# Modulation by column groups and selection products in the preamble, and a separate order of work for the last tile

### What is the reference?

```python
mod = jax.nn.silu(c) @ w_adaln + b_adaln
sh_msa, sc_msa, g_msa, sh_mlp, sc_mlp, g_mlp = jnp.split(mod, 6, axis=-1)
h = _modulate(_ln(x), sh_msa, sc_msa)
qkv = (h @ w_qkv + b_qkv).reshape(B, N, 3, nh, hd).transpose(2, 0, 3, 1, 4)
q, k, v = (qkv[0], qkv[1], qkv[2])
attn = jax.nn.softmax(jnp.einsum('bhqd,bhkd->bhqk', q, k) * hd ** (-0.5), axis=-1)
o = jnp.einsum('bhqk,bhkd->bhqd', attn, v).transpose(0, 2, 1, 3).reshape(B, N, C)
x = x + g_msa[:, None, :] * (o @ w_proj + b_proj)
xn = _modulate(_ln(x), sh_mlp, sc_mlp)
xf = xn.reshape(-1, C)
gate_logits = xf @ w_gate
topk_logits, topk_idx = jax.lax.top_k(gate_logits, TOP_K)
gates = jax.nn.softmax(topk_logits, axis=-1)
cw = jnp.sum(jax.nn.one_hot(topk_idx, NUM_EXPERTS, dtype=xf.dtype) * gates[..., None], axis=1)
hmid = jax.nn.gelu(jnp.einsum('tc,ech->eth', xf, w1) + b1[:, None, :], approximate=True)
eo = jnp.einsum('eth,ehc->etc', hmid, w2) + b2[:, None, :]
moe = jnp.einsum('te,etc->tc', cw, eo).reshape(B, N, C)
return x + g_mlp[:, None, :] * moe
```

### Which lines change?

In the preamble the modulation weights are loaded in two column parts: four of the six vectors first, then the first chunk of x, then the other two vectors. The product puts each vector into a partition group of 32 of its own in one PSUM bank, and a row of ones in the weights adds the 1 to the scales. For tiles 0 and 1, four products with a 0/1 matrix cut from the identity copy shift and scale to the 128 partitions in PSUM, and DVE normalises these two tiles from there; GpSimd normalises tiles 2 and 3 from the transfers through DRAM. ScalarE makes the high parts of the attention's weights, DVE the low ones. The second part of the modulation product stands ahead of the first query and key product.

At the end, the first expert's w1 is split in pieces, on ScalarE in periods 9, 11 and 13 and on DVE after periods 11, 13 and 14. Period 15 has an order of its own on DVE and ScalarE. GpSimd handles the last tile's inverse deviation before it sends the rows of tiles 12 and 13, and it waits for the last two sends together.

The diff, cut to its core:

```diff
-        assert 9 * C + KT * B <= TPC * 3 * C
+        assert 9 * C + KT * B <= TPC * 3 * C and 4 * B == P
         mods2_flat = mods2[:].rearrange("p i k c -> p (i k c)")
-        mod_sb = mods2_flat[0:B, 0:6 * C]
+        mod_sb = mods2_flat[:, 0:2 * C].rearrange("p (h c) -> p h c", c=C)
+        tile_of = mods2_flat[0:2 * B, 2 * C:2 * C + 2 * P].rearrange("b (i s n) -> b i s n", i=2, s=SEQS)
...
         @block.sync
         def _(sp):
             sp.dma_start(c_sb[:, 0, :], cond).then_inc(ld_c, 16)
+            def load_ada(half):
+                cols = slice(MOD_A * C * half, MOD_A * C + 2 * C * half)
+                sp.dma_start(w_ada_sb[:, 0:KF, cols],
+                             w_ada[0:KF * P, cols].rearrange("(k p) n -> p k n", p=P)).then_inc(ld_ada[half], 16)
+                sp.dma_start(w_ada_sb[0:CR, KF, cols], rows_rep(w_ada)[:, cols]).then_inc(ld_ada[half], 16)
+                sp.dma_start(w_ada_sb[CR:CR + 1, KF, cols], b_ada[cols].unsqueeze(0)).then_inc(ld_ada[half], 16)
+            sp.wait_ge(ada_ones, 1)
+            load_ada(0)
             sp.dma_start(x_sb[:, 0:TPC, :], x_v[:, 0:TPC, :]).then_inc(ld_x0, 16)
-            sp.dma_start(w_ada_sb[:, 0:KF, :],
-                         w_ada[0:KF * P, :].rearrange("(k p) n -> p k n", p=P)).then_inc(ld_ada, 16)
-            sp.dma_start(w_ada_sb[0:CR, KF, :], rows_rep(w_ada)).then_inc(ld_ada, 16)
-            sp.dma_start(w_ada_sb[CR:CR + 1, KF, :], b_ada.unsqueeze(0)).then_inc(ld_ada, 16)
+            load_ada(1)
             for c in range(1, NT // TPC):
                 sp.dma_start(x_sb[:, TPC * c:TPC * (c + 1), :],
                              x_v[:, TPC * c:TPC * (c + 1), :]).then_inc(ld_x, 16)
...
             def send_modulation(half):
                 sp.wait_ge(mod_ready, half + 1)
-                cols = slice(2 * MODN * half, 2 * MODN * (half + 1))
-                sp.dma_start(mods_dram[:, cols], mod_sb[:, cols]).then_inc(mods_out, 16)
+                cols = slice(MOD_A * C * half, MOD_A * C + 2 * C * half)
+                n = B * (2 if half else MOD_A)
+                sp.dma_start(mods_dram[:, cols].rearrange("b (k c) -> k b c", c=C),
+                             mod_sb[0:n, half, :]).then_inc(mods_out, 16)
                 sp.wait_ge(mods_out, 16 * (half + 1))
...
             send_modulation(0)
-            spread_mods1(0)
             spread_mods1(1)
+            spread_mods1(2)
             send_modulation(1)
+            sp.wait_ge(y1_other, 2)
             for u in range(2):
                 spread_mods2(u)
             for u in range(2):
                 spread_gates(u)
             for u in range(2, NP + 3):
-                if u < NP:
+                if 2 < u < NP:
                     spread_mods1(u)
...
             rstd1(slice(0, TPC), 1, 4)
             pool.wait_ge(rstd1_ready, 1)
-            norm1(0)
-            norm1(1)
+            norm1(2)
+            norm1(3)
...
-                if select_period(sent) < t or (select_period(sent) == t and t % 2 == 1):
+                if select_period(sent) <= t < NT - 1 and t % 2 == 1:
                     send_rows(sent)
                     sent += 1
             inverse_spread(NT - 1)
-            while landed < NP:
-                if sent == landed:
-                    send_rows(sent)
-                    sent += 1
+            while landed < sent:
                 rows_landed(landed)
                 landed += 1
+            while sent < NP:
+                send_rows(sent)
+                sent += 1
+            pool.wait_ge(rows_out, ROWS_OUT * NP)
+            pool.sem_inc(rows_sent, NP - landed)
...
         @block.scalar
         def _(act):
+            act.dma_start(wg[:, 0:KF, :], w_gate[0:KF * P, :].rearrange("(k p) n -> p k n", p=P)).then_inc(ld_small, 16)
+            act.dma_start(wg[0:CR, KF, :], rows_rep(w_gate)).then_inc(ld_small, 16)
             load_split(act, wqkv_raw, w_qkv, b_qkv, ld_qkv)
             act.wait_ge(ld_c, 16)
             nc.scalar.activation(c_sb[:, 1, :], c_sb[:, 0, :], ACT.Exp, scale=-1.0).then_inc(e_ready, 1)
-            act.dma_start(wg[:, 0:KF, :], w_gate[0:KF * P, :].rearrange("(k p) n -> p k n", p=P)).then_inc(ld_small, 16)
-            act.dma_start(wg[0:CR, KF, :], rows_rep(w_gate)).then_inc(ld_small, 16)
             load_split(act, wp_raw, w_proj, b_proj, ld_wp)
             for e in range(E):
                 act.dma_start(b2_b[:, e, :], b2[e, :].partition_broadcast(P)).then_inc(ld_b2, 16)
             def copy(dst, src):
                 return nc.scalar.activation(dst, src, ACT.Copy)
+            def weight_hi(dst, raw, s):
+                for k in range(KF):
+                    copy(dst(k, slice(0, P)), raw(k, slice(0, P)))
+                copy(dst(REST, slice(0, KB)), raw(KF, slice(0, KB))).then_inc(s, 1)
...
+            def first_w1_hi(part):
+                wait_apart(act, ld_w1, SPLIT_LD)
+                if part < KF:
+                    last = copy(w1f[0][:, part], w1_raw[:, part])
+                    if part == KF - 1:
+                        last.then_inc(w1hi, 1)
+                else:
+                    copy(w1f[0][0:KB, REST], w1_raw[0:KB, KF]).then_inc(w1hi, 1)
...
             evict = {"T1": evict_x, "QK": evict_qk, "V": evict_v, "OT": evict_o}
+            act.wait_ge(ld_qkv, SPLIT_LD)
+            act.wait_ge(pads_ready, 2)
+            weight_hi(*qk_parts, wqk_hi)
+            weight_hi(*v_parts, wv_hi)
             act.wait_ge(gw_done, 1)
             copy(gate_w[:], ps[:, 0:E, 0:C]).then_inc(gw_ready, 1)
             for kind, n in FIRST:
                 evict[kind](n)
+            act.wait_ge(ld_wp, SPLIT_LD)
+            weight_hi(*p_parts, wp_hi)
             chosen = 0
             for t in range(NT):
                 softmax(t)
-                if t == NT - 2:
-                    w1_hi(0)
+                if t in (NT - 7, NT - 5, NT - 3):
+                    first_w1_hi((t - NT + 7) // 2)
                 if t == NT - 1:
+                    sum_logits(t - 2)
                     w2_hi(0)
                 routed = select_period(chosen) == t
                 first, *others = [job for job in own_jobs(t) if job[0] in evict]
                 evict[first[0]](first[1])
-                if t >= 2:
+                if 2 <= t < NT - 1:
                     sum_logits(t - 2)
+                if t == NT - 1:
+                    sum_logits(t - 1)
...
-            sum_logits(NT - 2)
             sum_logits(NT - 1)
...
+            def weight_lo(dst, raw, s):
                 for k in range(KF):
                     V.tensor_tensor(dst(LO + k, slice(0, P)), raw(k, slice(0, P)), dst(k, slice(0, P)), ALU.subtract)
                 lo = slice(2 * CR, RB + 1)
                 V.tensor_tensor(dst(REST, lo), raw(KF, lo), dst(REST, lo), ALU.subtract).then_inc(s, 1)
-            V.memset(sT[CR:CR + 1, KF, :], 1.0).then_inc(ident_ready, 1)
+            V.memset(w_ada_sb[CR:CR + 2, KF, :], 0.0).then_inc(dve_chain, 1)
+            V.memset(sT[CR:CR + 2, KF, :], 1.0).then_inc(ident_ready, 1)
+            chain[0] += 1
+            dve.wait_ge(dve_chain, chain[0])
+            V.memset(w_ada_sb[CR:CR + 2, KF, SC_A * C:SC_A * C + C], 1.0)
+            V.memset(w_ada_sb[CR:CR + 2, KF, SC_M * C:SC_M * C + C], 1.0).then_inc(ada_ones, 1)
+            dve.wait_ge(ident_ready, 2)
+            for kind in range(2):
+                rows = slice(B * kind, B * (kind + 1))
+                last = V.tensor_copy(tile_of[rows], ident[rows, B * kind:B * kind + 2 * SEQS].rearrange(
+                    "b (i s) -> b i s", s=SEQS).unsqueeze(3).broadcast_to([B, 2, SEQS, N]))
+            last.then_inc(tile_ready, 1)
...
             def modulation(half):
                 dve.wait_ge(mod_done, half + 1)
-                cols = slice(2 * MODN * half, 2 * MODN * (half + 1))
-                link(V.tensor_copy(mod_sb[:, cols].rearrange("b (g n) -> b g n", n=MODN),
-                                   ps[0:B, 4 + 2 * half:6 + 2 * half, 0:MODN]))
-                scale = mod_sb[:, (SC_A, SC_M)[half]:(SC_A, SC_M)[half] + C]
-                V.tensor_scalar(scale, scale, 1.0, None, ALU.add).then_inc(mod_ready, 1)
-            dve.wait_ge(ld_x0, 16)
-            stats1(range(TPC))
-            dve.wait_ge(ld_qkv, SPLIT_LD)
-            dve.wait_ge(pads_ready, 2)
-            qk_raw = wqkv_raw[:, :, 0:2 * C].rearrange("p k (h d) -> p k h d", d=HD)
-            split_weight(lambda s, r: wqk[r, s, :, 0:HD], lambda k, r: qk_raw[r, k], wqk_ready)
-            modulation(0)
-            split_weight(lambda s, r: wv[r, s, :], lambda k, r: wqkv_raw[r, k, 2 * C:3 * C], wv_ready)
-            modulation(1)
-            dve.wait_ge(pads_made, 1)
-            dve.wait_ge(consts_ready, 8)
+                n = B * (2 if half else MOD_A)
+                V.tensor_copy(mod_sb[0:n, half, :], ps[0:n, 4 + 2 * half, 0:C]).then_inc(mod_ready, 1)
+            def norm1(t):
+                y = y1[:, t, 0:C]
```

(113 more changed lines are left out.)

### Where does the old version spend its time?

One profiled execution on the slowest core, in us unless ns is written; L12 is line 12 of the kernel. 1 busy time (PEld: TensorE's weight loads), 2 busy tenths in 40 slices (PEclk: granted clock), 3 DMA queues, 4 the chain that ended last, 5 costly groups with the idle time before them and its releaser, 6 DMA issues.

```text
span 559.5 us, 15444 instructions
## 1 busy us (share of the span) xinstructions
PE 471.2 (84%) x5568; PEld 442.1 (79%) x5568; DVE 333.3 (60%) x836; ACT 252.8 (45%) x576; POOL 199.8 (36%) x232
## 2 busy tenths in 40 slices
PE   0857989979898899661499998989999999999990
PEld 0137978878797799551499998979999999999990
DVE  5463397748768677867647653575674454455451
ACT  1014445444464536351377543757574444444440
POOL 7056033463654724213422432123343332223321
PEclk9958899869897969855599998999999999999996
DMA  8786105842523235165458644265333222223220
GB/s 285 231 181 131 46 2 119 297 112 105 136 101 87 96 88 168 64 223 164 176 176 287 223 113 122 83 195 172 91 91 90 77 70 65 69 85 91 79 75 7
DMA packets 36468, 71.00 MB, mean 127 GB/s; under 512 B 4203, under 2 KB 24813, under 8 KB 36410
## 3 DMA queue, kind: packets, MB, share of 16 engines
q1 hardware_dynamic: 28802, 47.94, 30.7%
q0 software_dynamic: 5872, 20.06, 9.7%
q10 hardware_dynamic: 1736, 2.23, 1.3%
HBM read 49.27 MB, written 21.68 MB: 127 GB/s over the span
## 4 chain that ended last, share of the span: by engine, by line
PE 60%; issue 14%; POOL 9%; DVE 7%; DMA 6%; SPq 2%; ACT 1%; DVEq 0%; POOLq 0%
PE ps L1402 21%; PE ps L1415 21%; PE ps L1179 9%; POOL rows_scratch L592 5%; PE ps L1320 5%; DMA w_ada_sb<-in_L_cond_b_adaln_dram 2%; PE ps L1204 2%; DMA rows_scratch<-pad_rows 2%; POOL y L571 1%; PE ps L1197 1%; PE ps L1306 1%; POOL y L572 1%; POOL y L573 1%; DMA mods<-mods_scratch 1%; PE ps L1205 1%
## 5 line engine op out<-in xcount | busy, mean ns | idle before, releaser
L1402 PE MATMUL ps<-xT,w1s 128*128 128x256 f32 (+1 forms) x1071 | 133.6, 287 | 8.9 <-issue 4.5
L1402 PEld LDWEIGHTS ps<-xT,w1s 128*128 128x128 f32 (+1 forms) x1071 | 131.9, 196 | 9.8 <-issue 5.0
L1415 PE MATMUL ps<-w2s,hs 128*128 128x288 f32 x918 | 126.9, 297 | 0.0
L1415 PEld LDWEIGHTS ps<-w2s,hs 128*128 128x128 f32 x918 | 122.5, 188 | 1.0 <-DVE hs L1130 0.7
L648 POOL DMA_INDIRECT out_dram<-y_out,item_to x34 | 39.9, 1175 | 161.3 <-DVE y_out L1149 139.8
L1130 DVE TENSOR_TENSOR hs<-h,hs 128x512 fp32r<-128x512 f32 (+1 forms) x85 | 52.5, 637 | 59.5 <-ACT hs L787 59.4
L786 ACT ACT_TABLE_LOAD x17 | 21.8, 1283 | 109.7 <-PE ps L1402 109.7
L1179 PE MATMUL ps<-h,wqk 128*128 128x256 f32 (+1 forms) x448 | 64.0, 298 | 1.5 <-DVE h L899 1.5
L592 POOL DMA_INDIRECT rows_scratch<-y,places x32 | 36.8, 1149 | 71.4 <-issue 70.4
L1179 PEld LDWEIGHTS ps<-h,wqk 128*128 128x128 f32 (+1 forms) x448 | 59.1, 202 | 3.0 <-issue 1.9
L786 ACT ACTIVATE h<-ps 128x512 f32<-128x512 f32 (+1 forms) x85 | 47.6, 560 | 16.2 <-PE ps L1402 8.6
(11 more groups left out here) (178 smaller groups left out, 653.9 us busy)
## 6 DMA issues: line engine op xcount, KB each, us to landing
mods<-mods_scratch SPq DMA_DIRECT2D x16, 432.0 KB, 5.9
xr<-rows_scratch SPq DMA_DIRECT2D x18, 360.0 KB, 3.4
w_raw<-in_L_cond_w_dram SPq DMA_DIRECT2D x4, 1296.0 KB, 7.9
item_g<-rows_scratch SPq DMA_DIRECT2D x17, 288.0 KB, 4.4
mods<-mods_scratch SPq DMA_DIRECT2D x16, 288.0 KB, 5.6
w_raw<-in_L_cond_w_dram SPq DMA_DIRECT2D x4, 1152.0 KB
rows_scratch<-pad_rows SPq DMA_DIRECT2D x5, 648.0 KB, 8.1
x_sb<-in_x_dram SPq DMA_DIRECT2D x4, 576.0 KB, 15.3
```

The lines of the kernel that those rows point to most:

```text
L1402: last = M(unit_slot(j), w1s[e % 2][rows, a, j, :], xT[rows, b, :], start=(k == 0), stop=(k == len(PAIRS) - 1))
L1415: last = M(ps[:, 4 + i, 0:C], hs[:, a, j, rows], w2s[e % 2][:, b, j, :], start=(j == 0 and k == 0), stop=(j == HJ - 1 and k == 2))
```

### What were the times without the change?

| what | value |
|---|---|
| median of 3 runs | 564.41 us (558.23 to 565.24) |
| the profiled execution's own time | 561.27 us |
| its span | 559.5 us |
| TensorE matmul busy | 471.2 us (84%) |
| VectorE (DVE) busy | 333.3 us (60%) |
| ScalarE (ACT) busy | 252.8 us (45%) |
| GpSimd (POOL) busy | 199.8 us (36%) |
| mean granted TensorE clock | 0.894 of full speed |
| TensorE busy, 25 to 38 us | 6.13 of 13 us |
| TensorE busy, 56 to 220 us | 149.81 of 164 us |
| TensorE busy, 240 to 275 us | 10.48 of 35 us |
| TensorE busy, 275 to 559.5 us | 265.63 of 284.5 us |

### What did the forecast say?

The prediction took TensorE to be starved in the preamble and tail, and to bound the periods and experts: 564.4 - 12 - 7 + 1, about 546 us, 8 times in 10 between 538 and 554.

### Did it help?

New time over old: 0.968, so faster.

The changed kernel took 542.84 us (median of 4 executions, 541.2 to 545.72) and the kernel before 561.32 us beside it (556.92 to 565.24). The ratio is 0.968, with a 95% interval of 0.958 to 0.978: it is faster, by 18.5 us between the medians. The profiled execution took 542.55 us.

The account below looks back on a forecast made before the run.

Parts of the forecast that it names:

- 12 from the preamble: Preamble: the first query and key product comes at about 27 to 28 us instead of 39.75, 12 us less.
- 7 from the tail: End of the attention: both waits go, so the experts start about 7 us earlier relative to the attention.
- 1 given back: Periods: the pieces of w1's split, now inside them, may give back 1 us.
- The first query and key product at 27 to 28 us: Preamble: savings of about 3, 2 and 9 us, less about 2 us taken back, bring this product forward from 39.75 us.
- a bank for each vector: Modulation product in the preamble: one bank of 288 columns for each of four vectors saves about 2 us.
- 9 were forecast: Preamble: selection products and DVE's norm replace the store, broadcast and GpSimd's two norms, saving about 9 us.
- DVE's low parts, the gate transposes and the second modulation part take back about 2 us: Preamble: this work, now ahead of the first query and key product, costs about 2 us of the saving.
- The two waits of the tail, 3.9 and 3.6 us,: Last attention output behind routing of tiles 12 and 13 (3.9 us); inverse root behind four scatters (3.6 us); both go.
- The periods and experts are bound by TensorE and keep their length: Periods and experts after the preamble: TensorE is the limit there, so the change leaves their length as it was.
- The way to the other side: First periods wait for later tiles' broadcasts, w1's pieces delay evictions, TensorE's clock drops: about 560 us; chance within 2%: 0.14.

### Why was the prediction right, and which of its sizes were off?

The forecast was 546 us between 538 and 554, with a change of about 18 us: 12 from the preamble, 7 from the tail, 1 given back. Measured were 542.84 us and a change of 18.5 us. The main cause of the gain is the one that was named: TensorE stood idle in two places, for the modulation's way through DRAM and GpSimd ahead of the first product, and for the last tile's logits ahead of the experts. With the preamble changed alone the kernel took 546.92 us, a ratio of 0.981 (0.976 to 0.987) to the kernel before beside it, 10 to 11 us less; with the tail changed alone it took 555.56 us, a ratio of 0.993 (0.989 to 0.997), about 4 us less, and the trace of that shows the stretch from tile 13's scores to the experts cut from 57.7 to 50.9 us.

That the sum fits to within 1 us is in part luck. Between the two traces the way to the first scores product is 8.2 us shorter, where 12 were forecast for the query and key product just ahead of it; the end of the attention gives 7.0 where 6 were forecast; and 3.5 us lie in the periods and the experts, which were forecast to keep their length and differ by that much between executions.

- **The first query and key product at 27 to 28 us** was too early; it came at 30.2 us (39.75 before), 9.5 us gained and not 12, and at 29.5 to 30.2 us in the four other traces with the same order of work on TensorE. Term by term from the two traces: the modulation product starts 1.6 us earlier, not 3 (14.92 to 13.33 us). Its transfers are issued at 3.46 us and not at 1.72, since they now wait for DVE to lay the rows of ones. The product itself takes 3.3 us instead of 6.4; 2 had been expected and 3.1 came. The forecast spoke of a bank for each vector, but all four share one bank in partition groups of their own and run side by side; and the 6.4 us are no fixed size, the same twelve products of the old preamble took 8.8 us in the trace of the kernel with the tail changed alone. Then 1.5 us went into a wait that I had not seen: the product was done at 16.6 us, but DVE took its copy up at 18.09, behind the statistics of x, whose transfer now stands behind the first weights and landed at 16.2. From that copy until tiles 0 and 1 are both normed it is 5.1 us (18.09 to 23.15) instead of 16.0 (21.34 to 37.32), 10.9 gained where 9 were forecast. The rest of the way to the first product grew from 2.4 to 7.1 us.
- **The step that was mis-sized is "DVE's low parts, the gate transposes and the second modulation part take back about 2 us".** They took back 4.7. The gate weights' transposes and ScalarE's copy alone held tile 0's transpose for 3.7 us (21.94 to 25.61), and the second modulation part takes 3.2 us, of which 1.6 (DVE's low parts of tiles 0 and 1 end at 28.6 us) were on the path. Moving the transposes ahead of the modulation product brought the first product to 27.77 us, but the first scores product only to 44.03 us, against 44.5 to 47.6 in the changed kernel, and the kernel took 541.68 us: then TensorE waits for tile 3, which still comes through DRAM and GpSimd. The store of the modulation, 1.8 us before, took 5.6 us there; the transfers of the later x chunks are issued ahead of it and still run then. A further cost was left out of the forecast: the low parts of the output product's weights now end right ahead of the first scores product, and TensorE stands idle for 2.1 to 2.8 us there, against 0.9 before. With that wait moved to the first output product the idle time was 0.8 us, but the time shows no gain (543.93 us).
- **The two waits of the tail, 3.9 and 3.6 us,** were sized right. Both are gone in the changed kernel (0.03 and 0.1 us), and with period 15 in its old order the first is back at 3.95 us, the second stays away, and the way from tile 13's scores to the experts is 3.3 us longer. The whole stretch is 7.0 us shorter (57.7 to 50.7) and the two waits 7.4, so at most 0.4 us can be what w1's pieces give back, where 1 was forecast. GpSimd's order and w1's pieces were not tried one without the other. In the kernel before, the last piece of w1 (1.35 us on DVE, from 258.65 us) lay inside the wait for GpSimd and cost nothing; left there, it would have ended about 0.4 us after the inverse root was ready, an estimate from that trace.
- **"The periods and experts are bound by TensorE and keep their length"** holds for the change as far as the traces can show it, and not for the single execution. Over eight profiles the 13 periods took 160.6 to 166.9 us, in step with the granted clock (0.90 to 0.85) and not with what was changed: the changed kernel has 160.6 us in one trace and 163.5 in another, the kernel with the tail changed alone 166.5. In the experts 2.6 us less was seen between the first two traces; with either half alone the stretch was 281 to 282 us as well. So that was the one profiled execution of the kernel before: in it the first product of two items took 9.2 and 9.0 us at a granted clock of 0.81 and 0.83, where most take 7.5 us at 1.00.
- **The way to the other side** (waits for the broadcasts, w1's pieces, a lower clock, 560 us) did not come about. The clock granted in the periods was 0.85 to 0.90 in the seven traces with all or part of the change, and 0.88 in the kernel before. The transfers through DRAM did become a limit, by 0.6 us with the preamble changed alone and by 1.4 us with the transposes moved, but behind the gain and not in place of it.

### What carries over to other kernels?

When a wait is taken off a critical path, list the work that was hidden in it: here gate transposes and half a product had cost nothing and became 5 us of path, a weight split held the next product by 1 to 2 us, and a path through DRAM that still serves the next tiles set the limit close behind. At the end of a stage, look at what each engine does between the last tile's steps: two in-order queues that put an earlier tile's routing and scatters first held the whole experts' stage by 7 us. Where the clock moves a stretch by several us from execution to execution, cut the trace at events and compare the stretches; the medians of four executions say nothing about a change of 2 us.

### What did the runs show of the hardware?

Column groups run side by side. The first part of the modulation product, 24 products of 288 columns into four partition groups of 32, took 3.26 us; the second part, 12 products of the same shape into two groups, took 3.23 us in the same execution. Twice the products cost no more time. Both ran ahead of the trace's first record of the clock (34.4 us), and so at the lower level, as worked out below. In three other traces that record begins inside the second part, and it took 2.58 to 2.81 us. The Trainium skill, "TensorE: Matmul & The Clock Gate", section "Part 3: Packing small matmuls — row/col tiling", says that matmuls with different column tiles run concurrently in the array and gives 2.38 times for three of them; the trace agrees in kind, with about twice the rate for four groups against two.

A small store takes longer among other transfers. The kernel before stores the modulation in two halves of one shape (32 rows of 3456 bytes): the first landed in 1.8 us, issued at 22.7 us with the DMA engines busy for 0.25 of that time, and the second in 5.3 us, issued at 27.6 us with a busy share of 0.75. In the changed kernels the first store took 5.4 to 6.1 us when issued at 18.1 to 18.7 us, while x was still being loaded. Its shape is another one (128 rows of 1152 bytes), and that costs time too: the second store, of 64 such rows, took 3.5 us in the changed kernel with the DMA engines busy for only 0.07 to 0.09 of the time. How much of the 5.4 to 6.1 us is the shape was not tested. The Trainium skill, "DMA: Bandwidth & Descriptors", section "Issuing engines are not separate DMA queues", says that all these transfers run on the same 16 DMA engines and interleave; that fits the longer landing.

The clock differs between executions of one program, and the profile does not always show it. The same 56 products took 6.98 us in one and 8.81 us in another execution of the changed kernel. The first trace's record of the clock begins at 29.3 us, ahead of these products, the second's at 34.4 us. In the second the products follow each other every 0.21 us up to 34.4 us and every 0.12 us from there on. In the kernel before, the same products stand 0.21 us apart where the granted clock is 0.50 (1.2 GHz) and 0.12 us apart where it is 1.00 (2.4 GHz). So ahead of its first record TensorE ran at the lower level, though the views print 1.00 for that time. In all eight traces the clock granted at the end of the attention was low (0.60 to 0.69 of full speed from tile 13's scores to the experts), where TensorE waits most.
